# A fused linear-attention and mixture-of-experts layer: the down product of an expert tile cut at 128 and 48 rows instead of 88 and 88, for pairs of tiles, and the down weights loaded in four parts

**Trace summary.** The page is one execution under the profiler, slowest core; times in us unless marked ns, Lnnn a source line. Parts: engine busy times, 40 slices in busy tenths (PEclk is TensorE's granted clock), DMA queues, the critical chain, the costliest instruction groups (busy, mean ns, idle before and its releaser), DMA issues.

```text
span 1129.7 us, 23755 instructions
## 1 busy us (share of the span) xinstructions
PE 1063.0 (94%) x6256; PEld 779.2 (69%) x6257; DVE 574.0 (51%) x1750; ACT 375.9 (33%) x1015; POOL 543.8 (48%) x449
## 2 busy tenths in 40 slices
PE   3999999999999769979999999999999999999998
PEld 3776777767767426547777777777777777777755
DVE  3446676566665544324444444444444444444445
ACT  1435535445444210113333333333333333333310
POOL 2000447347355267206666666666666665656620
PEclk9999999999999889999999999999999999999999
DMA  5313447357355368426666666666666666666578
GB/s 184 90 57 108 136 132 225 122 156 214 111 168 171 111 199 264 154 64 107 99 103 102 101 102 103 102 102 102 102 102 102 102 102 99 102 106 94 96 200 285
DMA packets 140182, 146.41 MB, mean 130 GB/s; under 512 B 13462, under 2 KB 131958, under 8 KB 140150
## 3 DMA queue, kind: packets, MB, share of 16 engines
q0 software_dynamic: 41472, 54.65, 28.8%
q1 hardware_dynamic: 92096, 84.49, 26.4%
q10 hardware_dynamic: 6582, 6.85, 2.2%
HBM read 69.93 MB, written 76.01 MB: 129 GB/s over the span
## 4 chain that ended last, share of the span: by engine, by line
PE 55%; issue 1%; ACT 0%; DVE 0%
PE pb L1637 24%; PE pb L1647 18%; PE pb L1625 4%; PE pb L1657 4%; PE pb L1676 3%; PE pb L1691 2%; ACT xeT L1504 0%; DVE wgu L1597 0%; ACT sg L1517 0%
## 5 line engine op out<-in xcount | busy, mean ns | idle before, releaser
L1490 POOL DMA_INDIRECT acc_d<-ye,token x224 | 349.4, 1560 | 272.6 <-DMA acc_d<-ye,token 113.6
L1637 PE MATMUL pb<-wgu,xeT 128*128 x896 | 304.8, 461 | 2.2 <-ACT xeT L1504 2.2
L254 POOL DMA_INDIRECT rows_d<-xp,slots x192 | 187.0, 974 | 240.2 <-issue 168.3
L1647 PE MATMUL pb<-wd,hT 88*128 x896 | 234.6, 384 | 9.3 <-issue 9.0
L1637 PEld LDWEIGHTS pb<-wgu,xeT 128*128 128x128 f32 x896 | 170.6, 191 | 63.4 <-issue 3.6
L1517 ACT ACTIVATE sg<-pb 128x177 f32<-128x177 f32 x224 | 71.7, 320 | 384.2 <-PE pb L1637 384.2
L1647 PEld LDWEIGHTS pb<-wd,hT 88*128 88x128 f32 x896 | 152.1, 190 | 30.3 <-issue 17.0
L1554 DVE COPY token<-xp 128x1 uint32<-128x1 uint32 x224 | 34.5, 154 | 263.4 <-ACT sg L1517 254.3
L903 PE MATMUL pg<-xnT,wqk 128*128 128x256 f32 x512 | 118.1, 382 | 0.2 <-ACT xnT L544 0.2
L1543 DVE COPY ye<-pb 128x256 f32<-128x256 f32 x224 | 95.2, 425 | 42.8 <-PE pb L1647 25.4
L903 PEld LDWEIGHTS pg<-xnT,wqk 128*128 128x128 f32 x512 | 94.9, 190 | 17.4 <-issue 5.2
(11 more groups left out here) (201 smaller groups left out, 1048.9 us busy)
## 6 DMA issues: line engine op xcount, KB each, us to landing
xp<-rows_d SPq DMA_DIRECT2D x224, 128.5 KB, 2.3
wgu<-acc_d SPq DMA_DIRECT2D x16, 512.0 KB, 8.1
wgu<-in_L_ffn_gate_w SPq DMA_DIRECT2D x16, 352.0 KB
wgu<-in_L_ffn_up_w SPq DMA_DIRECT2D x16, 352.0 KB
wd<-in_L_ffn_down_w ACTq DMA_DIRECT2D x2, 2816.0 KB
rows_d<-pad_row SPq DMA_DIRECT2D x8, 514.0 KB
xt<-in_L_attn_x SPq DMA_DIRECT2D x16, 256.0 KB, 3.3
xr<-in_L_attn_x SPq DMA_DIRECT2D x16, 256.0 KB, 3.8
```

Source lines behind the costliest of these rows:

```text
L254: pool.indirect_dma_start(R["rows_d"][:, :], bass.IndirectOffsetOnAxis(ap=R["slots"][:, p, b * ST + t, k:k + 1], axis=0), R["xp"][p][b][:, ...
L1490: pool.indirect_dma_start(acc_d[s % 2][:, :], bass.IndirectOffsetOnAxis(ap=token[s][:], axis=0), ye[z][:], None, compute_op=ALU.add).then_ ...
L1637: ins = nc.tensor.matmul(pb[:, 2 + p, 0:WIDE], xeT[p][:, k, :], wgu[:, bass.ds(e, 1), k, :].rearrange("p o c -> p (o c)"), start=(k == 0), ...
L1647: ins = nc.tensor.matmul(pb[:, 6 + p, 0:D], hT[p][:, k, :], wd[0:MH, bass.ds(e, 1), k, :].rearrange("p o d -> p (o d)"), start=(k == 0), s ...
```

**Starting point.**

- median of three runs: 1135.73 us (1134.49 to 1138.56)
- the profiled execution: its own time, its span: 1131.72 us, 1129.7 us
- busy over the span: TensorE, VectorE, ScalarE, GpSimd: 94%, 51%, 33%, 48%
- mean granted TensorE clock: 0.986 of full speed
- expert stage, 600 to 1000 us: TensorE busy, granted clock, DMA share: 98%, 1.00, about 0.63
- tiles in these 400 us: 155, which is 2.58 us for each
- in the same stretch, GpSimd before the additions: waits for the DMA of an earlier addition: 77.6 us, 63 times, longest 1.6 us
- ... for the copy of its own data (DVE): 42.9 us, 35 times
- ... put down to "issue": 39.0 us, 58 times
- in the same stretch, VectorE before a tile's token copy: waits for the DMA of an addition: 7.1 us, 7 times
- middle stage, 380 to 410 us and 410 to 440 us: TensorE busy, granted clock: 22.7 us at 0.73, 22.7 us at 0.89

**Reference program.**

```python
logits = xf @ w_router                      # 32 experts
scores = sigmoid(logits)                    # top 6 experts of 4 of 8 groups, by scores + bias
combine[t, e] = scores of the chosen experts, else 0
g = einsum('th,ehm->etm', xf, gate_w)       # h = 256, m = 176
u = einsum('th,ehm->etm', xf, up_w)
eo = einsum('etm,emh->eth', silu(g) * u, down_w)
routed = einsum('te,eth->th', combine, eo)
shared = silu(xf @ sh_gate_w) * (xf @ sh_up_w) @ sh_down_w    # width 352
return routed + shared + residual
```

**Change tried.** The down product of a tile is cut into rows 0 to 127 and rows 128 to 175 of the hidden width. For each pair of tiles the two 48-row products are issued one after the other, the even tile's with its operands on partitions 0 to 47 and the odd tile's on partitions 64 to 111, into different PSUM banks. The hidden values of a pair lie in one buffer, [even tile 176 | 16 zeros | last 48 of the odd tile | first 128 of the odd tile], so that three 128-column transposes turn a pair instead of four of 88. VectorE writes the odd tile's hidden values with two instructions instead of one, and copies both results of a pair after the odd tile. The odd tile's last 48 rows of down weights come from DRAM with each pair (48 KB), into partitions 64 to 111. The down weights in SBUF are loaded by eight DMAs over the first four shared blocks instead of two in the first.

```diff
@@ -26,7 +26,8 @@
 NSPAN = L // SPAN
 E, M, TOPK, G, TOPK_G = 32, 176, 6, 8, 4
 EG = E // G
-MH = M // 2
+MR = M - P
+HALF = P // 2
 MS = 2 * M
 EPS = 1e-5
 SCALE = DK ** -0.5
@@ -47,6 +48,7 @@
 FREE = 1
 SETS = 2
 HEADROWS = 32
+WD_PARTS = 4
 
 ROUTE_LINKS = 19
 SETUP_LINKS = 21
@@ -1110,6 +1112,8 @@
         table = t1("table", [P, 4])
         table_i = t1("table_i", [1, 4, P], I32)
         xe = [g["route"]["xp"][0][s // ST][:, s % ST, :] for s in range(SLOTS)]
+        rest = [wd[HALF:HALF + MR, n, 1, :] for n in range(UNROLL // 2)]
+        down_w = g["down_w"]
         ys = t1("ys", [P, 4, D])
 
         shared = ExitStack()
@@ -1177,6 +1181,10 @@
             for s in range(SLOTS):
                 row = sp.value_load(table_i[0:1, 0, s:s + 1], min_val=0, max_val=NROWS - P)
                 sp.dma_start(xe[s], rows_d[bass.ds(row, P), :]).then_inc(row_loaded[s], 16)
+                if s % 2:
+                    e = sp.value_load(table_i[0:1, 2, s:s + 1], min_val=0, max_val=E - 1)
+                    sp.dma_start(rest[s // 2], down_w[bass.ds(e, 1), P:M, :].rearrange("o p d -> (o p) d"))\
+                      .then_inc(row_loaded[s], 16)
             load_after(2, 1)
             store(1, 1)
             load_after(3, 0)
@@ -1185,6 +1193,13 @@
         @block.scalar
         def _(act):
             act.wait_ge(g["sh_loaded"], 64)
+
+            def load_down(c):
+                few = slice(c * (E // WD_PARTS), (c + 1) * (E // WD_PARTS))
+                act.dma_start(wd[:, few, 0, :], g["down_w"][few, 0:P, :].rearrange("e p d -> p e d"))\
+                   .then_inc(down_loaded, 16)
+                act.dma_start(wd[0:MR, few, 1, :], g["down_w"][few, P:M, :].rearrange("e p d -> p e d"))\
+                   .then_inc(down_loaded, 16)
 
             for i, s in EARLY:
                 for n, (f0, fn) in enumerate(FT):
@@ -1192,12 +1207,9 @@
                     q = (3 * s + n) % 2
                     act.wait_ge(gate_ready[q], 3 * i + u + 1)
                     nc.scalar.activation(sig[q][0:fn, :], pb[0:fn, 2 * q, :], ACT.Sigmoid).then_inc(sig_made[q], 1)
-                    if (i, s) == (0, 0) and n < 2:
-
-                        act.wait_ge(xs_loaded[n], 16)
-                        act.dma_start(wd[0:MH, :, n, :], g["down_w"][:, n * MH:(n + 1) * MH, :].rearrange(
-                            "e p d -> p e d")).then_inc(down_loaded, 16)
-            act.wait_ge(down_loaded, 32)
+                    if n == 1 and 2 * i + s < WD_PARTS:
+                        load_down(2 * i + s)
+            act.wait_ge(down_loaded, 32 * WD_PARTS)
 
         @block.gpsimd
         def _(pool):
@@ -1365,16 +1377,16 @@
                     hs_made=hs_made, y_ready=sh_y_ready, FT=FT,
                     blocks=[(n // 2, n % 2) for n in range(NBLK - LATE, NBLK)])
         stored = [sum(1 for i, s in EARLY if s == side) for side in range(2)]
-        phase_c(nc, sb, sem, sems, g, wd, table_i, xe, row_loaded, pb, sh_stored, stored, late)
-
-
-def phase_c(nc, sb, sem, sems, g, wd, table_i, xe, row_loaded, pb, sh_stored, stored, late):
+        phase_c(nc, sb, sem, sems, g, wd, rest, table_i, xe, row_loaded, pb, sh_stored, stored, late)
+
+
+def phase_c(nc, sb, sem, sems, g, wd, rest, table_i, xe, row_loaded, pb, sh_stored, stored, late):
 
     rows_d, acc_d, ident, wgu, shg, shu, shd, x2nT_d = (
         g[k] for k in ("rows_d", "acc_d", "ident", "wgu", "shg", "shu", "shd", "x2nT_d"))
     xs, xs_loaded, gate_ready, sig_made, sgu_made, hs_made, y_ready, FT, blocks = (
         late[k] for k in ("xs", "xs_loaded", "gate_ready", "sig_made", "sgu_made", "hs_made", "y_ready", "FT", "blocks"))
-    passed = g["passed"]
+    passed, down_w = g["passed"], g["down_w"]
     out = g["out"].rearrange("b l d -> (b l) d")
     with ExitStack() as own:
         def ring(name, n, shape):
@@ -1383,8 +1395,9 @@
         xeT = ring("xeT", 2, [P, KD, P])
         sg = ring("sg", 2, [P, M + 1])
         hg = ring("hg", 2, [P, M])
-        h = ring("h", 2, [P, M])
-        hT = ring("hT", 2, [MH, 2, P])
+        B_REST, B_MAIN = M + HALF - MR, M + HALF
+        hp = ring("hp", 2, [P, B_MAIN + P])
+        hT = [sb("hT0", [P, P], F32, own), sb("hT1", [P, 2 * P], F32, own)]
         ye = ring("ye", SLOTS, [P, D])
         token = [sb(f"token{s}", [P, 1], U32, own) for s in range(UNROLL)]
 
@@ -1420,6 +1433,10 @@
 
             return (UNROLL // SLOTS) * r + s // SLOTS
 
+        def loads(s):
+
+            return 32 if s % 2 else 16
+
         def off(r, s, n):
 
             return r + (s + n) // UNROLL, (s + n) % UNROLL
@@ -1435,6 +1452,10 @@
                         z = s % SLOTS
                         apart(sp, h_made[s % 2], use(*off(r, s, -SLOTS)) + 1, passed)
                         sp.dma_start(xe[z], rows_d[bass.ds(row, P), :]).then_inc(row_loaded[z], 16)
+                        if s % 2:
+                            e = sp.value_load(flat[0:1, bass.ds(2 * P + UNROLL * r + s, 1)], min_val=0, max_val=E - 1)
+                            sp.dma_start(rest[s // 2], down_w[bass.ds(e, 1), P:M, :].rearrange("o p d -> (o p) d"))\
+                              .then_inc(row_loaded[z], 16)
 
                 one_round(0, True)
                 with sp.Fori(1, ROUNDS) as r:
@@ -1507,7 +1528,7 @@
                 def hidden_turned(r, s):
                     p = s % 2
                     act.wait_ge(h_turned[p], use(r, s) + 1)
-                    nc.scalar.activation(hT[p][:].rearrange("p k t -> p (k t)"), pb[0:MH, 4 + p, 0:2 * P], ACT.Copy)\
+                    nc.scalar.activation(hT[p][:], pb[:, 4 + p, 0:(1 + p) * P], ACT.Copy)\
                       .then_inc(hT_made[p], 1)
 
                 def one_round(r, first, last):
@@ -1547,7 +1568,7 @@
                         p = s % 2
                         dve.wait_ge(sg_made[p], use(r, s) + 1)
                         z = s % SLOTS
-                        dve.wait_ge(row_loaded[z], 16 * held(r, s) + 16)
+                        dve.wait_ge(row_loaded[z], loads(s) * (held(r, s) + 1))
 
                         if not first:
                             dve.wait_ge(added[z], 16 * (held(r, s) - 1))
@@ -1555,12 +1576,17 @@
                         nc.vector.tensor_tensor(hg[p][:], pb[:, 2 + p, 0:M], sg[p][:, 0:M], ALU.mult)\
                           .then_inc(hg_made[p], 1)
                         dve.wait_ge(hg_made[p], use(r, s) + 1)
-                        nc.vector.scalar_tensor_tensor(out=h[p][:], in0=hg[p][:], scalar=sg[p][:, M:M + 1],
-                                                       in1=pb[:, 2 + p, M + 1:WIDE], op0=ALU.mult, op1=ALU.mult)\
-                          .then_inc(h_made[p], 1)
-                        if not (first and s < 2):
+                        for c0, c1, at in (((0, M, 0),), ((0, P, B_MAIN), (P, M, B_REST)))[p]:
+                            ins = nc.vector.scalar_tensor_tensor(
+                                out=hp[s // 2 % 2][:, at:at + c1 - c0], in0=hg[p][:, c0:c1], scalar=sg[p][:, M:M + 1],
+                                in1=pb[:, 2 + p, M + 1 + c0:M + 1 + c1], op0=ALU.mult, op1=ALU.mult)
+                        ins.then_inc(h_made[p], 1)
+                        if p == 1 and not (first and s < 2):
+                            taken(*off(r, s, -3))
                             taken(*off(r, s, -2))
 
+                for pair in range(2):
+                    nc.vector.memset(hp[pair][:, M:B_REST], 0.0)
                 one_round(0, True)
                 with dve.Fori(1, ROUNDS) as r:
                     one_round(r, False)
@@ -1619,7 +1645,7 @@
                 def turn_rows(r, s):
                     p = s % 2
                     z = s % SLOTS
-                    pe.wait_ge(row_loaded[z], 16 * held(r, s) + 16)
+                    pe.wait_ge(row_loaded[z], loads(s) * (held(r, s) + 1))
                     pe.wait_ge(xeT_made[p], use(r, s))
                     for k in range(KD):
                         ins = nc.tensor.transpose(pb[:, p, k * P:(k + 1) * P], xe[z][:, k * P:(k + 1) * P], ident[:])
@@ -1639,23 +1665,28 @@
                                                start=(k == 0), stop=(k == KD - 1))
                     ins.then_inc(gu_ready[p], 1)
 
-                def down(r, s, e):
+                def down_main(r, s, e):
                     p = s % 2
                     pe.wait_ge(hT_made[p], use(r, s) + 1)
                     pe.wait_ge(ye_made[p], use(r, s))
-                    for k in range(2):
-                        ins = nc.tensor.matmul(pb[:, 6 + p, 0:D], hT[p][:, k, :],
-                                               wd[0:MH, bass.ds(e, 1), k, :].rearrange("p o d -> p (o d)"),
-                                               start=(k == 0), stop=(k == 1))
-                    ins.then_inc(ye_ready[p], 1)
+                    nc.tensor.matmul(pb[:, 6 + p, 0:D], hT[p][:, 0:P],
+                                     wd[:, bass.ds(e, 1), 0, :].rearrange("p o d -> p (o d)"), start=True, stop=False)
+
```

(22 more changed lines are left out.)

**Outcome.** New time over old: 1.0028, so close to no change.

The kernel after takes 1138.22 us (median of 20 runs, 1134.55 to 1139.41), the kernel before, in the same comparison, 1134.45 us (1130.0 to 1140.16). The ratio is 1.0028, 95% interval 1.0016 to 1.0040: slower by about 3 us, where 34 us less were forecast. The profiled execution took 1137.83 us, its span is 1135.9 us, at a mean granted clock of 0.986 as before.

The account below looks back on a forecast made before the run. It took TensorE, busy 98% of the expert stage, as the bound, with the additions' loop almost as slow. 1135.7 - 25 (expert stage) - 9 (middle stage) = 1101.7 us; predicted 1102 us, range 1079 to 1124 us.

Parts of the forecast that it names:

- Running side by side: Expert stage: two row groups make four down records take about 0.6 us instead of 0.87 us.
- The saved transpose: Expert stage: TensorE sheds one of four hidden transposes in each pair of tiles, 0.11 us.
- The named rival: Expert stage: additions' loop already limits, pair stretches from 5.16 to 5.3 us, costing 16 us, total 1143 us; slower 0.07.
- the 4.70 us: Expert stage: spacing of addition starts where the DMA of the addition two tiles earlier released them.
- The middle stage: Quarter weight loads remove TensorE's stall of about 7 us and 2 us of slow clock: 9 us gained.

**Why the prediction was wrong.**

**The main cause.** The forecast took 25 us off the expert stage, 0.22 us for each of 112 pairs of tiles, held back from 0.38 us that TensorE was to shed (one transpose of four, 0.11, and the 48-row products side by side, 0.27). That step failed: the paired products took nothing off an undisturbed pair (4.99 us before, 5.01 us after). It gave no price to the way from full-height products to 48-row ones and back, and none to what a lighter tile then waits for. By the starts in the trace a pair won 0.11 us by the transpose and 0.24 us by the four records (0.87 to 0.63), and lost 0.20 us on the products around them and 0.16 us in a wait, which comes to nothing. Besides, each round of eight tiles grew by 0.43 us, 11 us over 26 rounds, about half of it where TensorE waits at the head of the round. Together with some 5 us at the two ends of the stage this ate the 10 us that the smaller weight loads gained: 6 us more in the two profiled executions, 3 us by all runs. The parts, each with its run:

- **Running side by side was right, its surroundings were not.** The prediction gave the four 48-row records 0.6 us instead of 0.87 us, by analogy with score products in four row groups. They take 0.63 us. It left out what going from full-height products to 48-row ones and back costs: on both sides the next weight load starts only behind the running product instead of under it (0.33 us without a load, 0.1 us more for the product ahead and 0.1 us for the one behind, and a longer last record). This could be read before the change: in the kernel before, the load behind the 32-row score products comes after the same 0.33 us, while loads between 88-row and 128-row products stay hidden. With both products on the same partitions, so without any overlap but in the same shape, a pair took 5.43 us; with full-height products in their place 5.05 us. The shape costs 0.38 us a pair and the overlap returns 0.42 us: a net gain of 0.04 us a pair, about 5 us in all; by the whole kernels it is 1143.5 us with full-height products against 1138.2 us. The Trainium skill, page "TensorEngine Tiling (Array Packing)", section "Key Properties", says that a change of tiling mode, unlike a change of tile, drains the TensorE. The trace agrees: at each such change the load starts 0.33 us after the load before it has ended, instead of under the product, and between 48-row products there is no such gap.
- **The saved transpose was real, but handed to a wait.** Three instead of four transposes save 0.11 us a pair. In the tile that has only the 128-row down product, TensorE then comes to the next gate and up product before ScalarE has written its operand: rows of the kernel after, timeline,

```profile
800.79 0.38 ACT L1525 ACTIVATE xeT<-pb 128x256 f32<-128x256 f32 x1
...
801.31 0.89 PEld L1663 LDWEIGHTS pb<-wgu,xeT 128*128 128x128 f32 x4 [0.30 <-issue]
801.32 1.45 PE L1663 MATMUL pb<-wgu,xeT 128*128 x4
```

  ScalarE ends at 801.17 and the load starts at 801.31. By starts alone such a tile would take 1.19 + 0.22 + 0.22 + 0.44 = 2.07 us; it takes 2.23. Turning the rows one product earlier took the wait away and brought the pair from 5.01 to 4.80 us, by 0.21 us. Of these 0.16 us are the wait; for the other 0.05 us the timeline has an estimate, as the transposes that now follow the 48-row products lose 0.05 us there (0.27 instead of 0.22 us from their start to the next product's), where the gate and up product lost 0.10. The prediction took pairs as a sum of TensorE's work, when the work was cut unevenly: one light tile, one heavy. The whole kernel did not gain by the new order, because the next point then grew: it took 1142.2 us.
- **A load of a register became visible.** At the head of a round TensorE's sequencer loads two experts' numbers between the hidden transposes and the down product, elsewhere at most one. A round exceeded four undisturbed pairs by 20.64 - 19.96 = 0.68 us before and by 1.03 us after. Without the two extra loads a round of the changed kernel fell from 21.07 to 20.31 us and the kernel to 1118.9 us, so 0.76 of the 1.03 us are theirs. What they cost in the kernel before, and why the head costs more now, no run shows. The prediction had not looked at these gaps at all, though a tile at 2.58 us against 2.50 us of starts pointed to them.
- **The named rival was not at work.** The prediction kept back a part of the gain, and put its worst case, on the loop of additions into DRAM. After the change VectorE waits for no addition in the 400 us looked at, and undisturbed pairs come at 5.01 us. With the expert numbers loaded once a round and the rows turned first, pairs come at 4.80 us; VectorE then waits 49 times for an addition in 400 us, and TensorE is not held. Whether the 4.70 us that the prediction read between two additions are a floor stays open, as no run came below 4.80 us a pair.
- **The middle stage was right.** 9 us were forecast for the smaller loads; alone they gave 1125.5 against 1135.2 us, and the wait of ScalarE in the DMA issue (12.35 us) is gone. In 410 to 440 us TensorE is now busy for 30.0 us at full clock, against 22.7 us at 0.89, which is the stall and the slow clock that were forecast to go. Of the 9.9 us by which the expert stage starts sooner, 2.1 us are lost in its first round (2.4 us with the smaller loads alone), where the granted clock is 0.50, the level of 1.2 GHz, for 10 us instead of about 3.
- **The end** costs 2.3 us that the prediction didn't count. VectorE copies results in pairs, waits 8.0 us for the last pair, and the first shared block behind it stands 2.2 us for VectorE, with a granted clock of 0.50 for the 3 us behind that. With the smaller loads alone this stretch took 56.0 us, as before, so it is the rest of the change that costs here; which part of it, no run separates.

What stays open: the 0.27 us a round that are left without the extra loads, which lie at two of its eight tiles (0.14 and 0.13 us) where the one remaining load starts later than elsewhere, and why the head of a round grew. A single load instruction takes 0.30 us in the trace (median of 190), and where two follow each other at the head of a round they start 0.75 us apart. That single loads hold the down product in mid-round, once the rows are turned first, is shown by their removal (21.38 to 19.28 us a round), with every load but one taken out together.

With the rows turned first and the expert numbers out of the way the kernel took 1088.4 us. That kernel uses one expert's weights for a whole round, so it tells where the time of this shape goes and is not a kernel that reaches the forecast; of those that keep every expert's weights, the one with the smaller loads alone was the fastest, at 1125.5 us.

**What to carry to other kernels.**

Price half-height products with the full-height ones around them: two of them side by side between full-height neighbours won 0.04 us of a hoped 0.27 us. Sixteen in a row would pay the way in and out once, but no run here varied their number. Look for such a price in the trace at hand: a weight load that comes late behind small products somewhere else in the kernel shows it. When an engine is trimmed by tenths of a microsecond a tile, look first for what now ends just in time beside it: the evacuation that feeds the next product, and the register loads that its sequencer runs between two products. Two DMAs of thousands of small rows, issued close together on the queue of an engine that also computes, held that engine for 12 us here; cut in four and spread out they did not, and that part alone brought 10 us.

**What the runs showed of the hardware.**

- Going from 128-row products to 48-row ones and back costs 0.38 us in float32 at full clock (5.43 against 5.05 us a pair of tiles). Among 48-row products on the same partitions, loads of 0.18 us stay hidden, and so do loads between 88-row and 128-row products.
- Two 48-row products on partitions 0 to 47 and 64 to 111 run side by side: their four records take 0.63 us, against 1.06 us on the same partitions and 0.86 us for full-height ones.
- A load of an expert's number into a register of TensorE's sequencer delays the products behind it: two such loads more in a round of eight tiles cost 0.76 us. The instruction itself takes 0.30 us.
- A DMA of 2816 rows of 1 KB, issued 3.4 us after another of the same size on the same queue, held ScalarE for 12.35 us; pairs of DMAs of 1024 and 384 rows, the pairs 16 us apart, took 0.4 and 0.6 to 0.75 us each.
